# A two-layer decoder: the score operands of the attention stacked in two row halves, and their products issued in pairs

## The edit

The stack has 8 terms instead of 6, so 64 rows a head (the two new terms are products of the second and third parts). Even heads lie in partitions 0 to 63, odd heads in 64 to 127, which halves the stack's columns; no padding is left, and the clearing is gone. The products are issued in pairs, an even head (rows 0 to 63, first bank half) and an odd head (rows 64 to 127, second half). The product that adds the maxima uses 32 rows, from partition 0 or 64, and `m_rows` and `nparts` hold their contents twice. The order of heads in a bank changes, so the bias, the maxima and the exponential use other access patterns. A chunk's reload takes 16 transfers of 128 KB instead of 12.

```diff
-TERMS = 6
-Q_TERMS = (0, 0, 0, 1, 1, 2)
-K_TERMS = (0, 1, 2, 0, 1, 0)
+TERMS = 8
+ROWS = TERMS * HD
+Q_TERMS = (0, 0, 0, 1, 1, 2, 1, 2)
+K_TERMS = (0, 1, 2, 0, 1, 0, 2, 1)
...
-        stack = big[:, :].bitcast(BF16).rearrange("p (c w h t) -> p c w h t", c=2, w=2, h=H)
+        stack = big[:, 0:8192].bitcast(BF16).rearrange("p (c w h t) -> p c w h t", c=2, w=2, h=H // 2)
...
-                if n in (0, 1, NCH, NCH + 1):
-                    sp.wait_ge((zeroed_0, zeroed_1)[p], 1 if n < NCH else 3)
+                if n == NCH:
+                    sp.wait_ge(w1_copied, NB * SECTIONS)
...
-                        sp.dma_start(stack[r:TERMS * HD:TERMS, p, w, :, :],
-                                     parts_dram[p][w].ap()[part].rearrange("(h d) t -> d h t", h=H)).then_inc(
+                        sp.dma_start(stack[r:P:TERMS, p, w, :, :],
+                                     parts_dram[p][w].ap()[part].rearrange("(i e) t -> e i t", i=H // 2)).then_inc(
                                          stacked[p], 16)
...
-                    for k in range(4):
-                        h = 8 * half + 4 * b + k
-                        mm = pe.matmul(dst[:, P * k:P * k + P], stack[:, p, 0, h, P * j:P * j + P],
-                                       stack[:, p, 1, h, P * j:P * j + P], start=False, stop=(k == 3),
+                for k in range(4):
+                    for b in range(2):
+                        r0, i = ROWS * b, 4 * half + k
+                        c0 = 512 * b + P * k
+                        mm = pe.matmul(bank[0][:, c0:c0 + P], stack[r0:r0 + ROWS, p, 0, i, P * j:P * j + P],
+                                       stack[r0:r0 + ROWS, p, 1, i, P * j:P * j + P], start=False, stop=(k == 3),
                                        skip_group_check=True)
...
-                    for k in range(4):
-                        h = m0 + k
-                        pe.matmul(dst[:, P * k:P * k + P], stack[:, p, 1, h, P * j:P * j + P],
-                                  stack[:, p, 0, h, P * j:P * j + P], start=False, stop=False,
+                for k in range(4):
+                    for b in range(2):
+                        r0, i = ROWS * b, 4 * half + k
+                        c0 = 512 * b + P * k
+                        pe.matmul(bank[1][:, c0:c0 + P], stack[r0:r0 + ROWS, p, 1, i, P * j:P * j + P],
+                                  stack[r0:r0 + ROWS, p, 0, i, P * j:P * j + P], start=False, stop=False,
                                   skip_group_check=True)
-                        mm = pe.matmul(dst[:, P * k:P * k + P], m_rows[:, h, :], mt_sb[:, g % 2, :], start=False,
-                                       stop=(k == 3), skip_group_check=True)
+                    for b in range(2):
+                        r0, h = ROWS * b, 8 * half + 2 * k + b
+                        c0 = 512 * b + P * k
+                        mm = pe.matmul(bank[1][:, c0:c0 + P], m_rows[r0:r0 + 2 * H, h, :],
+                                       mt_sb[r0:r0 + 2 * H, g % 2, :], start=False, stop=(k == 3),
+                                       skip_group_check=True)
...
-                dve.tensor_reduce(nmax[:, 8 * half:8 * half + 8], heads(bank[0][:, :]), AX.X, ALU.max,
+                dve.tensor_reduce(nmax[:, 8 * half:8 * half + 8].rearrange("p (k b) -> p b k", b=2),
+                                  bank[0][:, :].rearrange("p (b k q) -> p b k q", b=2, q=P), AX.X, ALU.max,
                                   negate=True).then_inc(s_free, 1)
...
-            for n in range(2):
+            for first in (0, H, ROWS, ROWS + H):
                 step(pool.affine_select(out=m_rows[:, :, :], in_=m_rows[:, :, :], compare_op=ALU.not_equal, fill=1.0,
-                                        base=-H * n, pattern=[[-1, H], [0, P]], channel_multiplier=1))
-            pool.memset(big[:, 0:8192], 0.0).then_inc(zeroed_0, 1)
+                                        base=-first, pattern=[[-1, H], [0, P]], channel_multiplier=1))
...
-            act.wait_ge(w1_copied, NB * SECTIONS)
-            act.copy(big[:, 4096:8192].rearrange("p (n d) -> p n d", d=D), over(zero_t[:, :], 32)).then_inc(zeroed_0, 1)
-            act.wait_ge(y_ready, NB * SECTIONS)
-            act.copy(big[:, 12288:16384].rearrange("p (n d) -> p n d", d=D), over(zero_t[:, :], 32)).then_inc(
-                zeroed_1, 1)
...
-            dve.wait_ge(w1_copied, NB * SECTIONS)
-            dve.memset(big[:, 0:4096], 0.0).then_inc(zeroed_0, 1)
             build_first(NCH, lambda *b: build_dve(dve, *b))
-            dve.wait_ge(y_ready, NB * SECTIONS)
-            dve.memset(big[:, 8192:12288], 0.0).then_inc(zeroed_1, 1)
```

More of the change, by code:

```diff
@@ L139, in decoder @@
         slots_zero = sem("slots_zero")
-        zeroed_0 = sem("zeroed_0")
-        zeroed_1 = sem("zeroed_1")
         pool_step = sem("pool_step")
@@ L244, in heads, with by_side @@
             return ap.rearrange("p (h q) -> p h q", q=P)
+        def by_side(ap):
+            return ap.rearrange("p (b x) -> p b x", b=2)
         def four(ap):
@@ L306, in restack @@
                 if n >= 2:
-                    sp.wait_ge(stacked[p], 192 * (n // 2))
+                    sp.wait_ge(stacked[p], 256 * (n // 2))
                 for w in range(2):
@@ L429, in scores @@
                         for n in range(2):
-                            m0 = 8 * half + 4 * b
-                            pe.matmul(heads(dst), anti_b[:, :], bias_sb[:, 0, n, m0:m0 + 4, :], start=(n == 0),
+                            pe.matmul(heads(dst), anti_b[:, :], bias_sb[:, 0, n, 8 * half + b:8 * half + 8:2, :], start=(n == 0),
                                       stop=False, skip_group_check=True)
@@ L450, in scores_t @@
                     dst = bank[1][:, 512 * b:512 * b + 512]
-                    m0 = 8 * half + 4 * b
                     if s == 0:
                         for n in range(3):
-                            pe.matmul(heads(dst), anti_b[:, :], bias_sb[:, 1, n, m0:m0 + 4, :], start=(n == 0),
+                            pe.matmul(heads(dst), anti_b[:, :], bias_sb[:, 1, n, 8 * half + b:8 * half + 8:2, :], start=(n == 0),
                                       stop=False, skip_group_check=True)
@@ L474, in attn_pe @@
                         n = t // CB
-                        pe.wait_ge(stacked[n % 2], 192 * (n // 2) + 192)
+                        pe.wait_ge(stacked[n % 2], 256 * (n // 2) + 256)
                         if n == 2 * NCH:
@@ L543, in exp_of @@
                     act.wait_ge(av_done, g - 1)
-                act.activation(probs[g % 2][:, 1024 * half:1024 * half + 1024], bank[1][:, :], ACT.Exp,
-                               scale=score_scale[:, s:s + 1]).then_inc(exp_done, 1)
+                act.activation(
+                    probs[g % 2][:, 1024 * half:1024 * half + 1024].rearrange("p (k b q) -> p b k q", b=2, q=P),
+                    bank[1][:, :].rearrange("p (b k q) -> p b k q", b=2, q=P), ACT.Exp, scale=score_scale[:, s:s + 1]).then_inc(exp_done, 1)
             for t in range(g0, g1 + 4):
@@ L627, in attn_dve @@
                     dve.wait_ge(s_free, 2 * t + 2)
-                    link(dve.tensor_copy(nparts[:, 0:H], nmax[:, :]))
-                    dve.tensor_tensor(nparts[:, H:2 * H], nmax[:, :], nparts[:, 0:H], ALU.subtract).then_inc(
-                        nm_ready, 1)
+                    high, low = (by_side(nparts[:, :])[:, :, H * n:H * n + H] for n in range(2))
+                    link(dve.tensor_copy(high, over(nmax[:, :], 2)))
+                    dve.tensor_tensor(low, over(nmax[:, :], 2), high, ALU.subtract).then_inc(nm_ready, 1)
                 if g0 <= t - 4 < g1:
@@ L744, in prep_act @@
             act.wait_ge(const_made, CONSTS)
-            act.wait_ge(bias_spread, len(BIAS_TERMS))
-            act.copy(big[:, 8192:16384].rearrange("p (n d) -> p n d", d=D), over(zero_t[:, :], 64)).then_inc(
-                zeroed_1, 1)
         LATE = 2 + 3 + 1 + 4 + 4 + 4 + 1 + 1 + FC
@@ L1061, in decoder @@
         cmp_sb = sb("cmp_sb", [P, NB * E])
-        PREP_STEPS = 8 + 2 + 2
+        PREP_STEPS = 8 + 2 + 4
         ROUTE = {5: ["weigh0"], 6: ["turn0"], 7: ["weigh1"], 8: ["turn1", "logits0"], 9: ["logits1"], 10: ["shift"],
@@ L1394, in decoder @@
         magic_t = scratch_b[:, 5700:5701]
-        hs = [big[:, 2048 * n:2048 * n + 2048].rearrange("p (c t) -> p c t", c=FC) for n in range(2)]
+        hs = [big[:, 8192 + 2048 * n:10240 + 2048 * n].rearrange("p (c t) -> p c t", c=FC) for n in range(2)]
         xq_b, xqT_b = (chunks[:, 5, 256 * k:256 * k + 256].bitcast(BF16) for k in range(2))
```

## The program it belongs to

```python
def _L0_attn_ref(x, ...):            # first attention, relative position bias
    q, k, v = (split_heads(x @ W + b) ...)
    energy = jnp.einsum('bhqd,bhkd->bhqk', q, k) + bias[None]
    att = jax.nn.softmax(energy / (scaling * temp), axis=-1)
    out = jnp.einsum('bhqk,bhkd->bhqd', att, v) ...
def _L1_attn_ref(x, ...):            # second, causal mask
    logits = jnp.einsum('bhqd,bhkd->bhqk', q, k) * scale
    logits = jnp.where(causal_mask, neg, logits)
def _L1_xattn_ref(key, query, value, mask, ...):   # third, with a given mask
    product = jnp.einsum('bqhd,bkhd->bhqk', q, k)
...
x = _layernorm(x + _L0_attn_ref(x, ...), axis=-1)
x = _layernorm(x + _L0_xattn_ref(x, ctx_1024, ...), axis=-1)
x = _layernorm(x + _L0_ffn_ref(x, ...), axis=-1)       # routed feed-forward, 4 layers
x = _layernorm(x + _L1_attn_ref(x, ...), axis=-1)
x = _layernorm(x + _L1_xattn_ref(ctx_1024, x, ...), axis=-1)
x = _layernorm(x + _L1_ffn_ref(x, ...), axis=-1)
```

## The kernel as it stood

| what | us |
|---|---|
| median of three runs (lowest to highest) | 1155.71 (1153.63 to 1157.63) |
| the profiled execution, time | 1153.98 |
| the profiled execution, span | 1152.2 |
| TensorE busy (share of the span) | 896.8 (78%) |
| VectorE busy | 594.9 (52%) |
| ScalarE busy | 540.3 (47%) |
| GpSimd busy | 198.3 (17%) |

### Its profile

One profiled execution on the slowest core, in us unless ns is written; L12 is line 12 of the kernel. 1 busy time (PEld: TensorE's weight loads), 2 busy tenths in 40 slices (PEclk: granted clock), 3 DMA queues, 4 the chain that ended last, 5 costly groups with the idle time before them and its releaser, 6 DMA issues.

```text
span 1152.2 us, 24800 instructions
## 1 busy us (share of the span) xinstructions
PE 896.8 (78%) x8714; PEld 731.1 (63%) x8714; DVE 594.9 (52%) x1736; ACT 540.3 (47%) x967; POOL 198.3 (17%) x228
## 2 busy tenths in 40 slices
PE   3399999674299999799889999647999999863443
PEld 2266666333299889798889899535776667641222
DVE  4345665465431414141313225337777778767887
ACT  1423323230176667476757667523444444445542
POOL 7111100000304232222222222220101111000000
PEclk9999999886599999899989999779999999985555
DMA  5633120085113232222223222332233332000000
GB/s 146 150 92 93 53 51 1 10 275 150 55 56 94 67 99 63 82 61 84 82 64 90 73 76 85 113 87 54 76 93 93 93 92 79 8 1 0 9 10 19
DMA packets 106122, 85.82 MB, mean 74 GB/s; under 512 B 10512, under 2 KB 96272, under 8 KB 106000
## 3 DMA queue, kind: packets, MB, share of 16 engines
q1 hardware_dynamic: 101584, 74.71, 22.8%
q0 software_dynamic: 4416, 9.45, 2.8%
HBM read 53.28 MB, written 29.80 MB: 72 GB/s over the span
## 4 chain that ended last, share of the span: by engine, by line
PE 47%; DVE 20%; POOL 9%; DMA 8%; issue 8%; ACT 6%; SPq 1%; ACTq 0%; POOLq 0%; DVEq 0%
PE bank L1323 7%; PE bank L1313 7%; POOL slots_x L1137 4%; POOL scratch_b L1145 3%; PE bank L529 3%; PE bank L454 3%; DVE nmax L613 3%; PE bank L439 3%; PE bank L466 3%; PE bank L463 3%; DVE x_all L595 2%; PE bank L431 2%; DMA rest<-slots_x 2%; PE bank L435 2%; PE bank L459 2%
## 5 line engine op out<-in xcount | busy, mean ns | idle before, releaser
L1313 PE MATMUL bank<-qkp 128*128 128x128 f32 x1472 | 201.0, 280 | 8.2 <-ACT qkp L1339 3.4
L1323 PE MATMUL bank<-big,qkp 128*128 x1472 | 199.4, 279 | 6.7 <-ACT qkp L1345 5.9
L544 ACT ACTIVATE scratch_e<-bank,score_scale 128x1024 f32<-128x1024 f32 x96 | 107.0, 1115 | 205.5 <-PE bank L466 205.5
L1313 PEld LDWEIGHTS bank<-qkp 128*128 128x128 f32 x1472 | 183.4, 196 | 12.3 <-issue 6.8
L1323 PEld LDWEIGHTS bank<-big,qkp 128*128 128x128 f32 x1472 | 181.6, 194 | 9.8 <-issue 9.5
L1362 DVE COPY qkp<-bank 128x128 f32<-128x128 f32 x184 | 53.4, 290 | 239.4 <-PE bank L1304 201.2
L613 DVE TENSOR_REDUCE nmax<-bank 128x8 f32<-128x1024 f32 x96 | 117.4, 1223 | 100.1 <-PE bank L439 99.5
L1339 ACT COPY qkp<-big 128x512 f32 x184 | 113.7, 618 | 89.0 <-issue 63.7
L1345 ACT ACTIVATE qkp<-bank 128x512 f32<-128x512 f32 x184 | 109.2, 593 | 38.6 <-PE bank L1313 30.1
L463 PE MATMUL bank<-big 128*128 128x128 bf16 x768 | 106.9, 220 | 0.0
L466 PE MATMUL bank<-mt_sb,m_rows 128*128 128x128 bf16 x768 | 106.9, 220 | 0.0
(11 more groups left out here) (252 smaller groups left out, 1388.4 us busy)
## 6 DMA issues: line engine op xcount, KB each, us to landing
rest<-slots_x SPq DMA_DIRECT2D x40, 256.0 KB
big<-parts_q SPq DMA_DIRECT2D x72, 128.0 KB
big<-parts_k SPq DMA_DIRECT2D x72, 128.0 KB
slots_y<-scratch_b SPq DMA_DIRECT2D x20, 256.0 KB
slots_y<-chunks SPq DMA_DIRECT2D x20, 256.0 KB
parts_q<-qkp SPq DMA_DIRECT2D x12, 384.0 KB, 2.5
parts_k<-qkp SPq DMA_DIRECT2D x12, 384.0 KB, 2.6
big<-in_L_ffn_W SPq DMA_DIRECT2D x1, 4096.0 KB, 21.5
```

Source lines behind the costliest of these rows:

```text
L544: act.activation(probs[g % 2][:, 1024 * half:1024 * half + 1024], bank[1][:, :], ACT.Exp, scale=score_scale[:, s:s + 1]).then_inc(exp_done, 1)
L1313: mm = pe.matmul(pb(2 + j % 2)[:, P * c:P * c + P], w1_block[j % 2][:, P * c:P * c + P], xsT_sb[j % 2], start=True, stop=True, skip_group_ ...
L1323: mm = pe.matmul(pb(6 + j % 2)[:, 0:D], hT_sb[j % 2][:, P * c:P * c + P], w2_sb[:, bass.ds(e + P * c, D)], start=(c == 0), stop=(c == FC - 1))
```

## Measured

Change in run time: +3.4%.

The changed kernel takes 1195.33 us (median of four runs, 1191.1 to 1198.83) against 1154.67 us for the kernel before, run beside it. The ratio is 1.034 (95% interval 1.032 to 1.037): it is slower, and the predicted range of 1098 to 1172 us does not hold it.

A forecast was written before the change was run, and what follows sets the result against it. TensorE was taken to bound the attention stages, VectorE next in the later two. From 1155.7 us, 35 us saved in attention and 4 us added at loads gave about 1125 us, range 1098 to 1172 us (8 times in 10).

The forecast's parts named there:

- TensorE bounds the attention stages: Attention stages: TensorE sets the pace, busy 87.59 of 90 us in the first, 137.98 of 150 us in the later two.
- Pairs on separate row groups overlap, at about 0.034 us a product, and save 1.0 us a sequence: Attention scores: 48 products a sequence take 1.62 instead of 2.64 us; 16 us saved in the first attention.
- The way to be slower: Transposed scores: TensorE empties at 16 row-count changes a sequence, 2.6 us more, 1230 us; any slowdown over 0.3% had chance 0.26.
- VectorE takes part of the gain in the second and third attention, 0.6 us of 1.0 being left: Later two attentions: waiting for VectorE's two maxima leaves 0.6 us saved a sequence, 32 x 0.6 = 19 us.
- Clearing and loads: even at the start, 2 us more at each of two loads: Start: 6.92 us clearing offsets added selections and transfer issues; larger chunks cost some 2 us at each of two exposed loads.

## Looking back

### Why the prediction was wrong

The main cause of the slower time: each change of the row count of its products costs TensorE 0.107 us, and the changed transposed scores make such a change after every pair, since the score products have 64 rows and the products that add the maxima 32. A pair there takes 0.162 us instead of 0.055. Giving the maxima product 64 rows, and changing nothing else, brought the kernel from 1195.3 to 1133.4 us, below the 1153.5 us of the kernel before; giving it 32 rows in the kernel before, with nothing else of the change, cost 149 us. The Trainium skill, in "TensorEngine Tiling (Array Packing)", section "Key Properties", says that "Changing tiling mode (not just tile) drains the TensorE". The runs agree, and put 0.107 us on each change. The traces show this price, and that the weights of the next product are loaded 0.06 us ahead where the count stays and not ahead where it changes; the emptying itself they do not show, since the recorded ends of products are modelled.

*TensorE bounds the attention stages.* Right: in 90 us of the first attention it was busy 97% before and 99% after, and what a sequence cost more went straight into the time. One sequence cost 1.05 us more there (10.25 instead of 9.20 us), the 16 together 15.8 us; from the second attention to the end it was 33.2 us, 1.04 us for each of 32 sequences.

*Pairs on separate row groups overlap, at about 0.034 us a product, and save 1.0 us a sequence.* The mechanism was right and stronger than forecast: in runs of one shape a pair takes 0.055 us, 0.0275 a product, and 48 products would save 48 x (0.055 - 0.0275) = 1.32 us. This is the step that failed, though: the forecast set this pace for all 48 products and gave the changes of shape no price. There are 22 a sequence: 7 inside each of the two halves of the transposed scores, and one into and one out of each of the four groups of products, which stand between masks, biases and transposes of 128 rows. At 0.107 us they cost 2.35 us against 1.32 us saved, 1.03 us more by this sum; 1.05 us was measured in the first attention. Even with one shape in each group eight changes stay, 0.86 us, and of the 1.32 us only 0.46 us are left by this sum; with 64 rows in the maxima product too a sequence there gained 0.36 us (9.20 to 8.84 us). The sum takes one price for all changes; in the chain of waits leaving a group cost 0.10 us (the bias products behind the scores, 1.40 instead of 1.30 us) to 0.14 us (the transposes behind the transposed scores, 0.42 instead of 0.28 us).

*The way to be slower.* The prediction named it: alternating 64 and 32 rows could empty TensorE, at 0.165 us a change and 77 us in all, with a time of 1230 us. It is what happened, with the price mis-sized (it is 0.107 us) and 16 changes a sequence counted where there are 22, so that its 2.64 us a sequence came near the 2.35 us above by two errors that offset each other. It was left out of the sum and of the range.

*VectorE takes part of the gain in the second and third attention, 0.6 us of 1.0 being left.* Not shown. With 64 rows in the maxima product the stretch from the second attention to the end became 7.3 us shorter than before, 0.23 us for each of 32 sequences; the first attention, measured the same way, became 4.5 us shorter (172.94 to 168.40 us), 0.28 us for each of 16. So four fifths were left where the forecast has three fifths. That VectorE's maxima take the difference was not isolated; in 150 us of those stages TensorE was then busy 133.71 us and VectorE 117.45 us.

*Clearing and loads: even at the start, 2 us more at each of two loads.* Wrong in sign: the first product came 3.9 us earlier, and the gap behind the routed feed-forward shrank from 28.16 to 25.07 us. At the start GpSimd ended its preparation and casts at 19.93 instead of 22.47 us, but the store that follows landed at 27.43 us (27.18 us before), so nothing of that reached the reload, and 16 issues of 0.60 us instead of 12 of 0.66 us put the last one 2.04 us later. The gain came from the landing of the last transfer, 3.02 us after its issue instead of 8.99 us at the start and 5.88 instead of 9.50 us behind the feed-forward. Why it landed sooner was not tried by itself; a transfer now writes 16 partitions instead of 8, with the same bytes. The Trainium skill, in "DMA: Bandwidth & Descriptors", section "Why a DMA increments its semaphore by 16 and not by 1", says that a transfer is spread over the largest number of engines up to 16 that divides the slowest dimension on both sides; an estimate from it is 8 engines before and 16 after. The traces fit it: the semaphores of these transfers were written nine times a transfer before (1296 times for 144) and sixteen times after (3072 for 192). That this made the landing sooner no run here isolates. So the kernel with 64 rows in the maxima product does not owe its whole lead over the kernel before to overlap: of the 16.3 us between the profiled spans (1152.2 and 1135.9 us) 7.4 us were won at the two loads and 11.8 us in the first attention and from the second one to the end, and 2.9 us were lost in between.

### What to carry to other kernels

Before packing small products into row groups, count the changes of row count in the instruction order: here each cost 0.107 us, twice the 0.055 us of a product of 128 columns, so a group of eight products overlapped in pairs (0.22 us saved) only just pays for entering and leaving (0.21 us by this price). Pad the smaller product with zero rows to the row count of its neighbours (or put equal shapes together): the 32 idle rows cost nothing, the change does. Fewer rows are no saving by themselves: a product of 64 rows with no partner took the same 0.055 us as one of 128.

### What the runs showed of the hardware

- A product with 32 rows next to one with 64, both starting at the same partitions, counts as a change just as 32 next to 128 does: 0.162 us a pair in the changed kernel, 0.16 us a product in the kernel before with 32 rows. A pair of 32 rows among its like takes 0.055 us.
- Products on separate row halves start together even if they were not issued next to each other. With 64 rows throughout and all even heads of a group issued ahead of the odd ones, eight even-head products stood ahead of eight odd ones, and the 16 passed in twelve places of 0.055 us. If they had started strictly in order, only the last even and the first odd one could have met. The Trainium skill, in "TensorE: Matmul & The Clock Gate", section "The mechanism", says that matmuls are "pc-monotone in start AND end", in strict order; this trace does not agree, and the measurement decides. How far ahead TensorE looks was not tried.
